# A graph layer with attention and experts on one core: three tiles aggregated inside the k loop, fp16 pairs in waiting, and one layer as the loop body

### What does this kernel compute?

```python
xn = layernorm(x)                                     # x: 6250 x 512, fp32
# graph part: 100000 edges, sorted by dst; mean of the source rows of each node
agg = segment_sum(xn[src], dst, num_segments=6250)
gnn = xn @ W1.T + b1 + (agg / deg) @ W2.T + b2
# linear attention, 16 heads of 32; k is needed of ALL rows before any row's output
q, k, v = relu(xn @ Wq.T), relu(xn @ Wk.T), xn @ Wv.T
vk = einsum("nhc,nhd->hcd", concat(v, 1), k)
mix = (q @ vk)[..., :-1] / ((q @ vk)[..., -1:] + 1e-15) @ Wproj.T + bproj
x = x + gnn + mix
# experts: softmax pooling over all rows picks 2 of 8 experts; then two gelu layers
x = x + sum_e g_e * gelu(gelu(ln(x) @ w1_e + b1_e) @ w2_e + b2_e)
```

### What was edited?

Tiles 0, 1 and 2 are aggregated inside the k loop, after its steps 36, 41 and 47, and tile 3 where tile 0 was; the layer loop then aggregates a tile 3, 2, 1 or 0 ahead of the one it works on, with three layers that aggregate none (1, 17, 33). An aggregated tile waits as an fp16 pair, written by ACT (high) and DVE (low) out of PSUM, and is turned by eight fp16 transposes where it was four fp32 ones; one ACT copy then takes both halves. One layer is the body of a loop where it was four, and the k loop's late steps are loops too. In the opening two tiles of x are loaded ahead of the others, the key weights' scale is worked out after one tile's statistics, and 3 tiles are normalized ahead where it was 6, with 5 in 3 steps after that where it was 3 in 2. The diff's core (of the PE block's k loop only the new lines):

```diff
 NS = 3
-SKEW = 0
+SKEW = 3
 OFF = 3
-LEAD = 6
+LEAD = 3
 G4 = 4
...
 KP = 28
+EARLY = {36: 0, 41: 1, 47: 2}
+LATE = ((30, 37), (37, 42), (42, T - NS - 1))
 SLOTS = 4
-LAYERS = ((1, T, 0), (T, T + 3, None))
+LAYERS = ((1, 2, None), (2, 17, 2), (17, 18, None), (18, 33, 1), (33, 34, None), (34, T, 0), (T, T + 3, None))
 
...
 def norm_slots(i):
 
-    n = LEAD + (3 * (i + 1) + 1) // 2
-    return range(n, min(LEAD + (3 * (i + 2) + 1) // 2, T + 2))
+    n, m = (LEAD + (5 * k + 2) // 3 for k in (i + 1, i + 2))
+    return range(n, min(m, T + 2))
 
...
+def stretch(eng, body, lo, hi):
+
+    with eng.Fori(lo, hi) as i:
+        body(i)
+
+
 def layers(eng, body):
 
     for lo, hi, skew in LAYERS:
-        a, b = min(max(-(-lo // SLOTS), 1), hi // SLOTS), hi // SLOTS
-        for i in range(lo, a * SLOTS if b > a else hi):
-            body(i, skew, i % SLOTS)
-        if b > a:
-            with eng.Fori(a, b) as g:
-                for k in range(SLOTS):
-                    body(g * SLOTS + k, skew, k)
-            for i in range(b * SLOTS, hi):
-                body(i, skew, i % SLOTS)
+        a, b = max(lo, 4), min(hi, T - 1)
+        if b - a < 2:
+            a = b = hi
+        for i in range(lo, a):
+            body(i, skew)
+        if a < b:
+            stretch(eng, lambda i: body(i, skew), a, b)
+        for i in range(b, hi):
+            body(i, skew)
 
 
...
-        k32, khl, kacc = work[:, 4], [work[:, 5 + b].bitcast(F16) for b in range(2)], work[:, 7]
+        k32, khl, kacc = work[:, 4], work[:, 5:7].rearrange("p a f -> p (a f)").bitcast(F16).rearrange(
+            "p (a f) -> p a f", a=2), work[:, 7]
...
-        ah = work[:, 8:12]
+        ah = work[:, 8:12].rearrange("p a f -> p (a f)").bitcast(F16).rearrange("p (a f) -> p a f", a=SLOTS)
...
+        ps_ta = bank[3][:, :].bitcast(F16).rearrange("p (q n) -> p q n", q=2 * C)
...
+            def turn_tile(t):
+
+                after(pe, s["t_taken"], t)
+                for q in range(2 * C):
+                    r = nc.tensor.transpose(ps_t[:, q, :], natural(t)[:, q * P:(q + 1) * P], ident16[:])
+                r.then_inc(s["t_made"], 1)
+
+            def key(t):
+
+                pe.wait_ge(s["t_taken"], t + 1)
+                after(pe, s["k32_made"], t)
+                after(pe, s["khi_made"], t)
+                three(ps_k[:, :], lambda c: tile(t)[:, c, :], lambda c: tile(t)[:, C + c, :],
+                      lambda c: wk[:, 0, c, :], lambda c: wk[:, 1, c, :], C).then_inc(s["k_made"], 1)
+
+            def gram(t, first=False, last=False):
+
+                pe.wait_ge(s["klo_made"], t + 1)
+                kh, kl = one(khl, t % 2)[:, 0:D], one(khl, t % 2)[:, D:2 * D]
+                for c in range(C):
+                    xh, xl = natural(t)[:, c * P:(c + 1) * P], natural(t)[:, D + c * P:D + (c + 1) * P]
+                    mm(bank[c][:, :], xh, kh, start=first, stop=False)
+                    mm(bank[c][:, :], xh, kl, start=False, stop=False)
+                    r = mm(bank[c][:, :], xl, kh, start=False, stop=last)
+                r.then_inc(s["g_made"], 1)
+
             n = 0
+            for i in range(-1, LATE[0][0]):
+                pe.wait_ge(s["lo_made"], i + 2)
+                turn_tile(i + 1)
                 for kind, c in STEPS.get(i, ()):
                     prepare(n, kind, c)
                     n += 1
+                if i == 0:
+                    pe.wait_ge(s["scales_made"], 1)
+                    pe.wait_ge(s["wk_hi"], C)
+                    pe.wait_ge(s["wk_lo"], C)
+                if i >= 0:
+                    key(i)
+                if i >= 1:
+                    gram(i - 1, first=(i == 1))
+            pe.wait_ge(s["lo_made"], T)
+            pe.wait_ge(s["steps_act"], STEPS_ALL)
+            pe.wait_ge(s["steps_dve"], STEPS_ALL)
+            pe.wait_ge(s["firsts_made"], 1)
+
+            def late(i):
+
+                turn_tile(i + 1)
+                key(i)
+                gram(i - 1)
+            for lo, hi in LATE:
+                stretch(pe, late, lo, hi)
+                if hi - 1 in EARLY:
+                    aggregate(EARLY[hi - 1])
+            for i in range(LATE[-1][1], T + 1):
+                if i + 1 < T:
+                    turn_tile(i + 1)
+                if i < T:
+                    key(i)
+                gram(i - 1, last=(i == T))
+                if i in EARLY:
+                    aggregate(EARLY[i])
...
-                    after(pe, s["ahT_lo"], t)
+                    after(pe, s["ahT_made"], t)
                     if isinstance(t, int) and t == 0:
                         pe.wait_ge(s["scales_made"], 3)
-                    for c in range(C):
-                        r = nc.tensor.transpose(ps_ta[:, c * P:(c + 1) * P], ah[:, (k - 1) % SLOTS, c * P:(c + 1) * P], ident[:])
+                    for q in range(2 * C):
+                        r = nc.tensor.transpose(ps_ta[:, q, :], one(ah, t % SLOTS)[:, q * P:(q + 1) * P], ident16[:])
...
-            for t in range(XI):
-                act.dma_start(xin[:, t, :], x[t * P:(t + 1) * P, :]).then_inc(x_loaded[t], 16)
+            def load_x(tiles):
+
+                for t in tiles:
+                    act.dma_start(xin[:, t, :], x[t * P:(t + 1) * P, :]).then_inc(x_loaded[t], 16)
+            load_x(range(2))
...
-            def keep_ah(t, k):
+            def keep_ah(t):
 
                 act.wait_ge(s["rd_made"], t + 1)
                 after(act, s["turned_ah"], t - SLOTS + 1)
-                F(ah[:, k % SLOTS, :], ps_agg[:, :], ACT.Copy, scale=rd[:]).then_inc(s["ah_made"], 1)
+                F(one(ah, t % SLOTS)[:, 0:D], ps_agg[:, :], ACT.Copy, scale=rd[:]).then_inc(s["ah_hi"], 1)
+
+            def take_tile(t):
+
+                act.wait_ge(s["t_made"], t + 1)
+                after(act, s["g_made"], t - OFF + 1)
+                F(tile(t), ps_t, ACT.Copy).then_inc(s["t_taken"], 1)
+
+            def take_key(t):
+
+                act.wait_ge(s["k_made"], t + 1)
+                after(act, s["klo_made"], t)
+                after(act, s["kacc_made"], t)
+                F(k32, ps_k[:, :], ACT.Relu, scale=SK).then_inc(s["k32_made"], 1)
+                after(act, s["g_made"], t - 1)
+                F(one(khl, t % 2)[:, 0:D], ps_k[:, :], ACT.Relu, scale=SK).then_inc(s["khi_made"], 1)
 
             act.wait_ge(s["consts"], 2)
-            for n in range(LEAD - 1):
-                normalize(n)
+            normalize(0)
+            load_x(range(2, XI))
+            normalize(1)
             act.wait_ge(s["scales_made"], 1)
             for c in range(C):
                 act.wait_ge(s["wk_turned"], c + 1)
                 F(wk[:, 0, c, :], bank[c][:, :], ACT.Copy, scale=scale[:, K_:K_ + 1]).then_inc(s["wk_hi"], 1)
-            normalize(LEAD - 1)
+            normalize(2)
             done = 0
-            for i in range(-1, T):
-                t = i + 1
-                if t < T:
-                    act.wait_ge(s["t_made"], t + 1)
-                    after(act, s["g_made"], t - OFF + 1)
-                    stored(act, t - OFF)
-                    F(xT[:, t, :, :], ps_t, ACT.Copy).then_inc(s["t_taken"], 1)
+            for i in range(-1, LATE[0][0]):
+                stored(act, i + 1 - OFF)
+                take_tile(i + 1)
...
+            def late(i):
+
+                take_tile(i + 1)
+                take_key(i)
+            for lo, hi in LATE:
+                stretch(act, late, lo, hi)
+                if hi - 1 in EARLY:
+                    keep_ah(EARLY[hi - 1])
+            for i in range(LATE[-1][1], T):
+                if i + 1 < T:
+                    take_tile(i + 1)
+                take_key(i)
+                if i in EARLY:
+                    keep_ah(EARLY[i])
...
-                    F(ahT[:, 0], ps_ta[:, :].rearrange("p (c n) -> p c n", c=C), ACT.Copy).then_inc(s["ahT_hi"], 1)
+                    F(ahT.rearrange("p a c n -> p (a c) n"), ps_ta, ACT.Copy).then_inc(s["ahT_made"], 1)
...
+                after(dve, s["ah_hi"], t + 1)
+                a2 = one(ah, t % SLOTS)
+                V.scalar_tensor_tensor(out=a2[:, D:2 * D], in0=ps_agg[:, :], scalar=rd[:], in1=a2[:, 0:D],
+                                       op0=ALU.mult, op1=ALU.subtract).then_inc(s["ah_made"], 1)
+
+            def split_key(t):
+
+                dve.wait_ge(s["k32_made"], t + 1)
+                dve.wait_ge(s["khi_made"], t + 1)
+                k2 = one(khl, t % 2)
+                V.tensor_tensor(k2[:, D:2 * D], k32, k2[:, 0:D], ALU.subtract).then_inc(s["klo_made"], 1)
+                dve.wait_ge(s["kacc_made"], t)
...
             dve.wait_ge(s["consts"], 2)
-            for n in range(3):
-                normalize(n)
+            normalize(0)
             for h in range(2):
                 dve.wait_ge(wk_loaded[h], 16)
                 largest(raw_w[WK][:, 2 * h:2 * h + 2], 6 + h)
-                if h == 0:
-                    normalize(3)
```

(83 more changed lines are left out.)

### Where does the old version spend its time?

The page is one execution under the profiler, slowest core; times in us unless marked ns, Lnnn a source line. Parts: engine busy times, 40 slices in busy tenths (PEclk is TensorE's granted clock), DMA queues, the critical chain, the costliest instruction groups (busy, mean ns, idle before and its releaser), DMA issues.

```text
span 1651.8 us, 31282 instructions
## 1 busy us (share of the span) xinstructions
PE 1552.1 (94%) x8596; PEld 770.2 (47%) x8597; DVE 1061.4 (64%) x2214; ACT 643.0 (39%) x980; POOL 855.3 (52%) x867
## 2 busy tenths in 40 slices
PE   4999999979999999999999999999999988999997
PEld 2555444534444444444444444444444443444443
DVE  8667512256666666666666666666666666666667
ACT  6788733302232222222222222222222234555554
POOL 1345340057777777777777777777777730000000
PEclk7999999999999999999999999999999998999999
DMA  8543230057777777777777777777777733122223
GB/s 309 182 128 122 96 107 1 33 152 222 229 236 228 222 225 230 227 227 228 226 227 226 234 223 222 227 229 229 225 227 228 225 123 122 51 102 102 102 102 114
DMA packets 113601, 296.03 MB, mean 179 GB/s; under 512 B 18634, under 2 KB 21220, under 8 KB 113292
## 3 DMA queue, kind: packets, MB, share of 16 engines
q0 software_dynamic: 62720, 205.57, 42.2%
q1 hardware_dynamic: 34912, 59.68, 10.8%
q10 hardware_dynamic: 15916, 30.11, 5.2%
HBM read 255.80 MB, written 39.49 MB: 179 GB/s over the span
## 4 chain that ended last, share of the span: by engine, by line
PE 51%; POOL 22%; issue 9%; DMA 5%; DVE 3%; ACT 1%; DVEq 0%; SPq 0%; ACTq 0%
POOL ring L500 22%; PE bank L527 11%; PE bank L528 11%; PE bank L532 11%; PE bank L589 5%; PE bank L590 5%; DMA ring<-table,src_col 4%; PE bank L684 2%; PE bank L685 2%; PE bank L686 2%; PE bank L779 1%; PE bank L738 1%; PE bank L745 1%; PE bank L664 1%; DVE ring L1487 1%
## 5 line engine op out<-in xcount | busy, mean ns | idle before, releaser
L500 POOL DMA_INDIRECT ring<-table,src_col x784 | 772.7, 986 | 353.4 <-issue 231.7
L589 PE MATMUL bank<-ring,onehot 128*128 x830 | 314.3, 379 | 50.1 <-issue 34.5
L590 PE MATMUL bank<-ring,onehot 128*128 x830 | 314.5, 379 | 0.0
L527 PE MATMUL bank<-wts,xT 128*128 128x512 f16 x588 | 224.6, 382 | 8.6 <-ACT work L939 6.0
L528 PE MATMUL bank<-wts,xT 128*128 128x512 f16 x588 | 224.4, 382 | 0.0
L1154 DVE TENSOR_TENSOR onehot<-iota_t,dst_col 128x512 f32 x244 | 169.1, 693 | 39.6 <-DVE iota_t L1148 32.2
L906 ACT ACTIVATE work<-bank,rd 128x512 f32<-128x512 f32 x49 | 33.7, 688 | 323.3 <-DVE rd L1165 282.6
L589 PEld LDWEIGHTS bank<-ring,onehot 128*128 x830 | 80.2, 97 | 157.0 <-issue 77.2
L532 PE MATMUL bank<-wts,xT 128*128 128x512 f16 x588 | 151.8, 381 | 0.0
L528 PE MATMUL bank<-wts,work 128*128 128x512 f16 x392 | 150.7, 384 | 0.0
L527 PE MATMUL bank<-wts,work 128*128 128x512 f16 x392 | 150.2, 383 | 0.0
(11 more groups left out here) (271 smaller groups left out, 2805.6 us busy)
## 6 DMA issues: line engine op xcount, KB each, us to landing
ring<-table,src_col POOLq DMA_INDIRECT x784, 3.8
x_rows<-work ACTq DMA_DIRECT2D x49, 256.0 KB, 4.0
work<-in_x ACTq DMA_DIRECT2D x48, 256.0 KB
ring<-x_rows SPq DMA_DIRECT2D x12, 1024.0 KB, 5.2
out_x<-ring SPq DMA_DIRECT2D x12, 1024.0 KB
table<-xT SPq DMA_DIRECT2D x46, 256.0 KB, 2.0
ring<-in_x SPq DMA_DIRECT2D x42, 256.0 KB, 2.7
xT<-in_L_mix_qkv_weight SPq DMA_DIRECT2D x2, 1024.0 KB, 8.9
```

What stands on the lines that cost most here:

```text
L500: pool.indirect_dma_start(ring[:, n, :], None, table[:, :], bass.IndirectOffsetOnAxis(ap=ap, axis=0)).then_inc(slot_loaded[n], 16)
L527: mm(out_, wh(c), mh(c), start=first and c == 0, stop=False)
L589: mm(ps_agg[:, :], w[:, k, :], rows[:, k, 0:D], start=start, stop=False, skip_group_check=True)
L590: r = mm(ps_agg[:, :], w[:, k, :], rows[:, k, D:2 * D], start=False, stop=stop, skip_group_check=True)
```

### What were the times without the change?

| what | value |
|---|---|
| time, median of 3 runs (range) | 1653.91 us (1651.51 to 1656.27) |
| profiled execution: its own time, its span | 1653.65 us, 1651.8 us |
| busy: PE, DVE, ACT, POOL | 1552.1 (94%), 1061.4 (64%), 643.0 (39%), 855.3 us (52%) |
| first key matmul on PE | 28.1 us |
| k loop, one step when PE is full (chain: steps 5.63 apart) | 5.63 us |
| last pieces of the k loop in the chain | 319.3 us |
| chain in the layer loop, 697.9 to 745.9 us, by line | POOL 52.4%, issue 18.8%, DMA into ring 10.9% |
| chain, one block's matmuls on PE (wide, wide, narrow) | 0.24, 0.22, 0.00 us |
| from 1400 to 1600 us (expert part), PE busy | 200.0 of 200.0 us |

### What did the forecast say?

The prediction took POOL's gather as the layer loop's limit, not PE, and summed 1654 - 62 (gathers moved) + 39 (early aggregations) + 8 (stalls and loop turns) - 5 (opening) = 1634 us, range 1618 to 1652 us.

### What happened to the run time?

Run time went up by 1.2%.

The changed kernel takes 1672.84 us (median of 7 runs, 1669.41 to 1678.67), the kernel before 1654.01 us (8 runs): a ratio of 1.0117, 95% interval 1.0098 to 1.0135. It is slower by 1.2%, where 1634 us was forecast. All ratios are of executions at the usual clock; one execution of the kernel before, beside the last experiment, took 2702.83 us at a mean granted clock of 0.556 and is in none of them.

A forecast was written before the change was run, and what follows sets the result against it.

The forecast's parts named there:

- That the gather limits the layer loop: Layer loop: POOL's gathers, 20.7 us a tile, set the pace; PE alone would need some 19.6 us.
- The 109 us that POOL was said to wait for PE's first release: Kernel before: 16 gathers fill the ring from 213 us, then POOL waits 109 us for PE's release at 338 us.
- The three early aggregations at 13 us each, 39 in all: K loop on PE: each aggregation adds 8 us of blocks and some 5 us of waits, 39 us in all.
- 5 us for stalls in the layers without an aggregation: Layer loop: layers without an aggregation let the ring fill, PE's need nears the gather's; 5 us taken for stalls.
- 3 us for loop turns in the k loop: Full k loop: the loop turns were taken to add another 3 us.
- The opening at -5 us: Opening: fewer normalizations ahead bring scaled weights some 7 us earlier, partly given back; gain about 5 us.
- The fp16 turn neutral: Turn of the aggregated tile: fp16 changes neither the gather's nor PE's limit, as the bytes turned are the same.
- The way to the other side: Layers: loop turn and DVE pass at 1.8 us a layer would cost 32 us more, 1666 us; slower given 0.09.
- 18 us of gain (-62 + 39 + 5): Early aggregation: 48 gathers moved under the k loop save 62 us, against 39 us on PE and 5 us of stalls.

The follow-up runs named there:

- the last experiment: The changed kernel with no tile aggregated early and the opening of before put back: 1666.99 us, 1.004 of the kernel before, which took 1659.35 us beside it.

### Why was the prediction wrong?

It forecast 1634 us, and the kernel took 1672.84, slower than the 1654.01 before.

- **That the gather limits the layer loop: right, but not around the bare layers.** POOL's stream of gathers runs at 1.30 us each before the change. The change takes 48 gathers out of it, 62.4 us at that rate, but the stream is only 37.8 us shorter than with nothing aggregated early. Beside a layer without an aggregation (a bare layer, below) PE sets the pace: there the chain of waits runs over PE alone for some 20 us. (The 109 us that POOL was said to wait for PE's first release before the change are two waits, 106.7 and 2.3 us; nothing in the sum rests on it.)
- **The three early aggregations at 13 us each, 39 in all: mis-sized.** They took 17.2, 16.5 and 17.5 us, 51.2 in all. The forecast had the matmuls at 8 us, which is right, and 5 us of waits, where waits and the clock behind them took about 9. In the first of the three PE waits 2.8 us for the one-hots, begins at a granted clock of 0.50, waits again for the last group of blocks (whose gathers go out only when PE has freed the first group), and runs part of the next k step at 0.50 too. With the one-hots made a step sooner and the last group added a step later, an early aggregation cost 7.6 to 8.0 us, and the kernel took 1650.82 us, 22 us less than the changed kernel.
- **5 us for stalls in the layers without an aggregation: the step that failed most.** POOL stood 10.4, 10.7 and 10.1 us in the three of them. The idea was that layers without an aggregation let the gather run ahead. But the ring has only 16 slots. Around the second of these layers PE frees a group of slots at 724.0 us and the next at 749.3. Two rows of the chain of waits show the gap between the last block's matmul and the next tile's first:

```profile
728.97 0.22 PE bank L606
...
747.86 0.24 PE bank L605
```

  At 724.0 us four slots were filled again already, and POOL fills the other 12 by 738.8; then it stands until 749.5. Put behind all the others instead, the three bare layers gave back 15.4 us of the stream and cost 41 behind it, so in place they are partly covered. Their cost in place is between 15 and 31 us, and some 25 us by the comparison with the kernel in which nothing is aggregated early.
- **3 us for loop turns in the k loop: not seen.** The k loop's steps are 5.63 us apart with and without the loop.
- **The opening at -5 us: wrong in sign within the k loop.** Tile 2 is turned 7.5 us sooner and tile 34 4.9 us later: ACT normalizes 5 tiles in 3 steps instead of 3 in 2, and PE's waits for ACT's keys rise from 6.0 to 12.4 us up to 210 us, with 5.8 us for a tile's low part. With the opening of before put back and nothing aggregated early the k loop ended as before (last tile turned at 312.25 us, 311.82 before), but the time stayed: 1.0040 of the kernel before, beside 1.0044 with the new opening. So end to end the opening is neither shown to gain nor to lose.
- **The fp16 turn neutral: right for PE, incomplete for the rest.** Eight fp16 turns take 0.45 us where four fp32 ones took 0.44. But with nothing aggregated early what is left of the change still costs 0.44%, 7 us, which the forecast had at nothing. Whether the fp16 pair or the loop of one layer makes it was not taken apart.
- **The way to the other side** was named as 1.8 us a layer for the loop turn and the DVE pass. Not so: with nothing aggregated early PE is busy 19.8 us for every 16 gathers from 600 to 1000 us, where it was 19.65 before, both under the 20.8 us that the gathers take. Most of the loss came at the few tiles that were moved.

The main cause of the measured outcome: aggregating three tiles early takes 48 gathers out of the stream, 62.4 us, and costs more than that. PE's k loop takes 51.2 us longer, more than half of it (some 28 us) waits and the lower clock behind them, and some 25 us of the saving are lost again because POOL stands before a full ring in the bare layers. With nothing aggregated early the kernel took 1663.58 us: this part, forecast at 18 us of gain (-62 + 39 + 5), is a loss of 12 of the 19 us. With only the waits hidden it took 1650.82 us, 0.9966 of the kernel before, though the bare layers stayed. Where the other 7 us lie is open. With the new opening the stream begins 6.5 us later, takes 2.6 us more, and the part behind it 4.2 us more, in one profile; with the old opening it begins on time and is longer.

### What carries over to other kernels?

Work moved to fill another engine's idle time costs PE not its busy time but that plus every wait for the partners that were not scheduled for it, and the slow clock that can follow a wait: make the operands a step sooner and put dense work between the part that frees a buffer and the part that needs what the freed buffer brings. A head start is worth only what the buffer between the two engines holds: before planning a stretch in which the producer is to run ahead, count the free slots, not the microseconds.

### What did the runs show of the hardware?

- A gather on POOL takes 0.95 us at the median (and 0.30 us to the next one), but one in four to six takes over 1.05 us, and the mean, which with those 0.30 us makes the pace of the stream, goes up with their share: 986 ns before, 990 after, 1002 with nothing early and the old opening. Counted in the timelines from 500 to 1300 us, 97 of 616 gathers before were over 1.05 us, 121 of 602 after, and 141 of 612 with nothing early and the old opening. Of those 141, 69 overlapped the one-hot comparison and 39 the addition of the bias to x, both DVE operations with two inputs in SBUF, where of the 471 short ones it was 60 and 17. But 38 of the long and 20 of the short ones overlapped a subtraction that has one of its inputs in PSUM, a like share. That any of these is a cause was not tested. (The Trainium skill, "SBUF — State Buffer", section "SBUF: two separate sides", says that a DVE operation with two SBUF inputs and a GpSimd operation that reads SBUF exclude one another on a shared port pair; no run here shows such a block, as 60 gathers that overlapped the one-hot comparison were not among the long ones.)
- PE's granted clock fell to 0.50 after idle stretches of under 3 us (in the changed kernel 2.8 us before 263.4 us), in a k loop that had run at 1.00 for over 100 us. A like stretch did not always do it: after 2.4 us of idle time before 308.4 us the clock stayed at 1.00, and in the kernel with the bare layers last, after 2.4 us before 308.1 us, it was 0.58 on the mean of the next 4.1 us. With the last group of an aggregation added one k step later, and so the same work and no idle time in that stretch, it stayed at 1.00.
